# Moving 96 of 4096 score banks of an attention from ScalarE's exponential to powers on GpSimd

### What is the reference?

```python
def _L0_attn_a_ref(x, Wq, Wk, Wv, Wu, bu):      # x: (1, 4096, 256), HEADS = 16, s = 16
    q = rope(x @ Wq.T); k = rope(x @ Wk.T); v = x @ Wv.T
    ...                                          # to (b, h, t, s)
    dot = jnp.einsum('bhqd,bhkd->bhqk', q, k) / jnp.sqrt(jnp.float32(s))
    att = jax.nn.softmax(dot, axis=-1)
    out = jnp.einsum('bhqk,bhkd->bhqd', att, v)
    ...
    return out @ Wu.T + bu

x = x + _L0_attn_a_ref(_layernorm(x), ...)
x = x + _L0_ffn_ref(_layernorm(x), ...)
x = x + _L0_attn_b_ref(_layernorm(x), ...)
x = x + _L0_ffn_ref(_layernorm(x), ...)
```

### What does the change do?

In the non-causal attention, three trips of three banks in each step give up their last bank (96 banks over four groups and eight steps). ScalarE does two banks of such a trip instead of three. VectorE copies the third from PSUM to SBUF (`moved`), and GpSimd raises e to it with an elementwise power into `powers`; both have two buffers. The value matmul of that bank is taken out of its tile and becomes a tile entry of its own, placed 18 trips later, or at the step's last trip if that comes earlier. The flags that open and close an accumulation are now set per head.

```diff
+ASIDE_AT = (1, 18, 35)
+ASIDE_LAG = 18
...
-    return banks, trips, tiles
+    aside = {}
+    if not causal:
+        trip_of = [t for t, (_, n) in enumerate(trips) for _ in range(n)]
+        for s in range(QC):
+            mine = [b for b, x in enumerate(banks) if x[0] == s]
+            for at in ASIDE_AT:
+                t = next(t for t in range(trip_of[mine[0]] + at, len(trips)) if trips[t][1] == 3)
+                aside[trips[t][0] + 2] = min(t + ASIDE_LAG, trip_of[mine[-1]])
+        entries = []
+        for s, k, pieces in tiles:
+            stay = [x for x in pieces if x[0] not in aside]
+            entries.append((max(trip_of[b] for b, _ in stay), s, k, stay))
+            entries += [(aside[b], s, k, [(b, p)]) for b, p in pieces if b in aside]
+        entries.sort(key=lambda x: (x[1], x[0]))
+        tiles = [x[1:] for x in entries]
+    return banks, trips, tiles, aside
...
-    tile_trip = [max(trip_of[b] for b, _ in x[2]) for x in tiles]
+    tile_trip = [max(aside.get(b, trip_of[b]) for b, _ in x[2]) for x in tiles]
...
+            moved = [S.sb(f"moved{i}", [P, QW]) for i in range(2)]
+            powers = [S.sb(f"powers{i}", [P, QW]) for i in range(2)]
+            base = S.sb("base", [P, 1])
...                                          # TensorE, add_values
-                            at += (bank - trips[trip][0]) * QW
+                            if bank in aside:
+                                pe.wait_ge(powered, g * ASIDES + (asides.index(bank) + 2))
+                                from_ = powers[asides.index(bank) % 2][:, at:at + w]
+                            else:
+                                at += (bank - trips[trip][0]) * QW
+                                from_ = probs[trip % PROBS][:, at:at + w]
...
-                                start=(i == tiles_before[s]), stop=(i == tiles_before[s + 1] - 1))
+                                from_, start=(i == first_of_head[s, h]), stop=(i == last_of_head[s, h]))
...                                          # TensorE, before the scores of trip t
                         pe.wait_ge(exp_done, g * T + (t - DEPTH + 1))
+                        if aside_of(t - DEPTH):
+                            pe.wait_ge(copied, g * ASIDES + (asides.index(sum(trips[t - DEPTH]) - 1) + 1))
...                                          # ScalarE
+                    if aside_of(t):
+                        n -= 1
                     nc.scalar.activation(probs[t % PROBS][:, 0:n * QW], scores[t % DEPTH][:, 0:n * QW], ACT.Exp).then_inc(exp_done, 1)
...                                          # GpSimd
+                nc.gpsimd.memset(base[:, :], math.e).then_inc(powered, 1)
+                with pool.Fori(0, GROUPS) as g:
+                    for i, bank in enumerate(asides):
+                        pool.wait_ge(copied, g * ASIDES + (i + 1))
+                        pool.wait_ge(powered, g * ASIDES + (i + 1))
+                        if i >= 2:
+                            pool.wait_ge(tile_done, g * TILES + aside_used[i - 2])
+                        nc.gpsimd.tensor_tensor(powers[i % 2][:, :], base[:, :].to_broadcast([P, QW]), moved[i % 2][:, :],
+                                                ALU.pow).then_inc(powered, 1)
...                                          # VectorE, in the loop over trips
+                    if aside_of(t):
+                        i = asides.index(first + n - 1)
+                        dve.wait_ge(scores_ready, g * BANKS + (first + n))
+                        if i >= 2:
+                            dve.wait_ge(powered, g * ASIDES + i)
+                        nc.vector.tensor_copy(moved[i % 2][:, :], scores[t % DEPTH][:, (n - 1) * QW:n * QW]).then_inc(copied, 1)
```

More of the change, by code:

```diff
@@ L1 @@
+import math
 from contextlib import ExitStack
@@ L663, in attend @@
     VW = GROUP * 2 * HD
-    banks, trips, tiles = attention_plan(N, causal)
+    banks, trips, tiles, aside = attention_plan(N, causal)
+    asides = sorted(aside)
+    ASIDES = len(asides)
+    aside_of = lambda t: trips[t][0] + trips[t][1] - 1 in aside
     BANKS, T, TILES = len(banks), len(trips), len(tiles)
@@ L670, in attend @@
     trip_of = [t for t, (_, n) in enumerate(trips) for _ in range(n)]
-    tile_trip = [max(trip_of[b] for b, _ in x[2]) for x in tiles]
+    tile_trip = [max(aside.get(b, trip_of[b]) for b, _ in x[2]) for x in tiles]
     ends = [[i for i in range(TILES) if tile_trip[i] == t] for t in range(T)]
-    used_by = [max(i + 1 for i, x in enumerate(tiles) if any(trip_of[b] <= t for b, _ in x[2])) for t in range(T)]
+    used_by = [max(i + 1 for i, x in enumerate(tiles) if any(trip_of[b] <= t and b not in aside for b, _ in x[2])) for t in range(T)]
+    aside_used = [next(i + 1 for i, x in enumerate(tiles) if any(y == b for y, _ in x[2])) for b in asides]
+    of_head = lambda s, h: [i for i in range(tiles_before[s], tiles_before[s + 1]) if any(p[1] == h for _, p in tiles[i][2])]
+    first_of_head = {(s, h): of_head(s, h)[0] for s in steps for h in range(GROUP)}
+    last_of_head = {(s, h): of_head(s, h)[-1] for s in steps for h in range(GROUP)}
     def near(bank):
@@ L726, in attend @@
         inverse = S.sb("inverse", [P, 2, QW])
+        if ASIDES:
+            moved = [S.sb(f"moved{i}", [P, QW]) for i in range(2)]
+            powers = [S.sb(f"powers{i}", [P, QW]) for i in range(2)]
+            base = S.sb("base", [P, 1])
+            copied, powered = S.sem("copied"), S.sem("powered")
         scores = [S.ps(f"scores{i}", [P, TRIPS[i] * QW]) for i in range(DEPTH)]
@@ L798, in add_values @@
                                 values[:, k, h * 2 * HD:(h + 1) * 2 * HD],
-                                probs[trip % PROBS][:, at:at + w],
-                                start=(i == tiles_before[s]), stop=(i == tiles_before[s + 1] - 1))
+                                from_, start=(i == first_of_head[s, h]), stop=(i == last_of_head[s, h]))
                         last.then_inc(tile_done, 1)
@@ L840, in _ @@
             nc.gpsimd.memset(k_split[HALF + SHIFT_ROW:HALF + LAST_TERM, :, :].bitcast(F32), 1.0).then_inc(ones_ready, 1)
+            if ASIDES:
+                pool.wait_ge(ones_ready, 2)
+                nc.gpsimd.memset(base[:, :], math.e).then_inc(powered, 1)
[7 more added lines that the diff above has]
+                                                ALU.pow).then_inc(powered, 1)
         @block.vector
```

### Where does the old version spend its time?

One profiled execution on the slowest core, in us unless ns is written; L12 is line 12 of the kernel. 1 busy time (PEld: TensorE's weight loads), 2 busy tenths in 40 slices (PEclk: granted clock), 3 DMA queues, 4 the chain that ended last, 5 costly groups with the idle time before them and its releaser, 6 DMA issues. The chain is left out here.

```text
span 4063.9 us, 60981 instructions
## 1 busy us (share of the span) xinstructions
PE 3533.9 (87%) x22104; PEld 1291.1 (32%) x22104; DVE 1016.3 (25%) x2078; ACT 3056.4 (75%) x3002; POOL 299.4 (7%) x201
## 2 busy tenths in 40 slices
PE   6599999999999999999974696699999998996297
PEld 3222222222222222222223463323233232234154
DVE  6600000000000000000026434412324123136642
ACT  3399999999999999999951112499898998992011
POOL 3300000000000000000010342000000000001043
PEclk9799999999999999999987898799899998998599
DMA  5710003000120003000021344712212122014133
GB/s 175 206 28 14 14 13 61 14 14 8 35 46 8 14 14 65 9 14 14 10 73 62 93 104 147 232 22 51 50 34 54 28 43 58 14 28 136 38 100 71
DMA packets 154759, 225.13 MB, mean 55 GB/s; under 512 B 23312, under 2 KB 97680, under 8 KB 152208
## 3 DMA queue, kind: packets, MB, share of 16 engines
q1 hardware_dynamic: 142160, 204.19, 18.2%
q0 software_dynamic: 12288, 16.79, 2.5%
HBM read 127.30 MB, written 76.55 MB: 50 GB/s over the span
## 5 line engine op out<-in xcount | busy, mean ns | idle before, releaser
L836 ACT ACTIVATE a_probs<-a_scores 128x1024 f32<-128x1024 f32 (+1 forms) x1756 | 1861.6, 1469 | 35.4 <-PE a_scores L816 35.1
L796 PE MATMUL a_sums<-a_probs,a_values 128*32 128x512 f32 x8192 | 1102.5, 611 | 6.4 <-ACT a_probs L836 3.1
L836 ACT ACTIVATE b_probs<-b_scores 128x1024 f32<-128x1024 f32 (+1 forms) x908 | 967.6, 1308 | 53.5 <-DVE b_scores L872 27.5
L816 PE MATMUL a_scores<-a_q_split,a_k_split 50*128 50x512 f32 x4096 | 871.6, 462 | 80.2 <-ACT a_probs L836 41.5
L816 PEld LDWEIGHTS a_scores<-a_q_split,a_k_split 50*128 50x128 f32 x4096 | 376.2, 187 | 1026.9 <-ACT a_probs L836 857.9
L796 PE MATMUL b_sums<-b_probs,b_values 128*32 128x512 f32 (+3 forms) x4608 | 582.9, 586 | 4.0 <-ACT b_probs L836 2.0
L816 PE MATMUL b_scores<-b_q_split,b_k_split 50*128 50x512 f32 (+3 forms) x2304 | 467.9, 446 | 92.9 <-ACT b_probs L836 43.2
L858 DVE COPY a_out_sb<-a_sums 128x512 f32<-128x512 f32 x32 | 22.1, 692 | 1764.0 <-PE a_sums L796 1764.0
L816 PEld LDWEIGHTS b_scores<-b_q_split,b_k_split 50*128 50x128 f32 x2304 | 216.8, 190 | 570.1 <-ACT b_probs L836 434.6
L872 DVE TENSOR_TENSOR b_scores<-b_scores,b_band 128x256 f32<-128x256 f32 (+2 forms) x560 | 181.7, 398 | 687.8 <-PE b_scores L816 686.9
L796 PEld LDWEIGHTS a_sums<-a_probs,a_values 128*32 128x32 f32 x8192 | 161.7, 108 | 355.6 <-issue 333.6
(11 more groups left out here) (317 smaller groups left out, 2033.4 us busy)
## 6 DMA issues: line engine op xcount, KB each, us to landing
qk_parts<-a_part SPq DMA_DIRECT2D x64, 256.0 KB, 4.0
qk_parts<-b_part SPq DMA_DIRECT2D x64, 256.0 KB, 3.9
a_k_split<-qk_parts SPq DMA_DIRECT2D x96, 128.0 KB, 4.3
a_w<-in_w SPq DMA_DIRECT2D x24, 512.0 KB, 5.1
b_k_split<-qk_parts SPq DMA_DIRECT2D x96, 128.0 KB, 4.3
b_w<-in_w SPq DMA_DIRECT2D x24, 512.0 KB, 4.6
a_X<-in_x SPq DMA_DIRECT2D x16, 512.0 KB, 7.8
values<-a_v SPq DMA_DIRECT2D x8, 1024.0 KB, 4.4
```

The lines of the kernel that those rows point to most:

```text
L796: last = nc.tensor.matmul(sums[h * 2 * HD:(h + 1) * 2 * HD, lo:lo + w], values[:, k, h * 2 * HD:(h + 1) * 2 * HD], probs[trip % PROBS][:, ...
L816: last = nc.tensor.matmul(scores[t % DEPTH][:, at:at + w], k_split[head_rows(h, ROWS), h // 2, k * P:(k + 1) * P], q_split[head_rows(h, RO ...
L836: nc.scalar.activation(probs[t % PROBS][:, 0:n * QW], scores[t % DEPTH][:, 0:n * QW], ACT.Exp).then_inc(exp_done, 1)
```

### How fast was the old version?

| | |
|---|---|
| median of three runs | 4067.51 us |
| the profiled execution | 4065.7 us, span 4063.9 us |
| PE busy, whole span | 3533.9 us (87%) |
| ACT busy, whole span | 3056.4 us (75%) |
| DVE busy, whole span | 1016.3 us (25%) |
| POOL busy, whole span | 299.4 us (7%) |
| exponentials of attention a | first at 194.9 us, last starts at 2084.0 us |

### What happened to the run time?

Slower: a run takes 149.1% more time than it did.

The kernel takes 10126.88 us (median of four runs, 10124.32 to 10127.21) against 4068.93 us beside it: a ratio of 2.4912, with a 95% interval of 2.4842 to 2.4983. It is 6058 us slower, far outside the range that was forecast, 4018 to 4064 us.

What follows compares the result with a forecast made beforehand. The prediction took ScalarE to bound the first attention, with TensorE having room and GpSimd's power fitting; at most 43.6 us saved, less some 10 us of stalls, net about -33 us, gave 4035 us, range 4018 to 4064.

Steps and rivals of the forecast that it cites:

- I take the power to fit, without a row for it: GpSimd, first attention: each power of 512 elements per partition fits in about 18 us, so GpSimd stays off the path.
- the 18 us between two moved banks: GpSimd, first attention: about 17 trips of 1.06 us available for each power of 512 elements per partition.
- the way to be slower: First attention: powers over 18 us make GpSimd set the pace; at 20 us each, 1920 us, kernel near 4110; slower 0.16.
- 14 times an add of the same size: GpSimd's room per power, judged from an existing add of 1024 elements that took 2.49 us.
- ScalarE's saving: First attention: 96 banks taken off ScalarE at 0.4545 us each, worth at most 43.6 us.
- TensorE's room: First attention: TensorE needs 1690 us over 1024 rounds of 1.65 us, against ScalarE's 1862; some 170 us of room.
- 10 us for the lone heads: TensorE, first attention: local stalls where a lone head lands beside a shortened trip eat some 10 us.
- The price of a lone head itself: TensorE, first attention: a head done alone later costs up to 1 us, 96 us at worst, 1786 in all.

### Why was the prediction wrong?

**The main cause: one power of 128 x 512 elements takes 81.9 us on GpSimd.** The prediction's step that failed was "I take the power to fit, without a row for it", into the 18 us between two moved banks. 96 powers are 7864 us of work on one engine, in a stage that lasted 1890 us, and they ran back to back with 79 us of idle time between them. With a multiply of the same operands in place of the power, and all else of the change left, the instruction took 1.04 us and the kernel 4107.97 us instead of 10126.88. With the power on half the columns, and a multiply on the others, it took 41.1 us and the kernel 6259.52 us. So the cost is the power's own, 0.159 us a column: the base that is broadcast from one column is in the multiply too, and a start-up is no more than 0.3 us.

The Trainium skill, on the page "GPSIMD Engine Reference", section "Elementwise — side-by-side cycle accounting", gives about 2.6 cycles an element for a two-input operation on this engine, at 1.2 GHz. The multiply agrees, as an estimate by that page is 512 x 2.6 / 1200 = 1.11 us and 1.04 us was measured. The power took 79 times the multiply, 81.92 against 1.04 us.

**The path to the end was the one that the prediction named as the way to be slower.** It said that beyond 18 us GpSimd would set the pace and TensorE would wait at each lone head (the value work of one moved bank, done by itself later). Both happened: 498.69 of 500 us busy on GpSimd, and 5786 us of waits of TensorE. With 82.1 us from one power to the next in that reckoning, 96 x 82.1 = 7882 us in place of 1890, it gives 10060 us. So this side branch had the mechanism right, with 20 us for a power where it took four times as long; the forecast itself was built on the power being off the path. The chance given to it was too small, because an operation with no row in the trace was priced by a hope: 14 times an add of the same size was called room enough, and the power was 66 times one (half of 2.49 us).

**ScalarE's saving was about right.** At most 43.6 us was forecast. With the 96 banks off ScalarE, a multiply for the power, and the value matmuls left in their tiles, the kernel took 4037.17 us against 4064.42 beside it, 27 us less, and ScalarE's exponentials 36.8 us less.

**TensorE's room was not 170 us, and this alone was enough to turn the gain into a loss.** The prediction allowed 10 us for the lone heads, because it took TensorE to need only 1690 us without them, and 1786 at worst with them. It read the pace of an unhindered round (the scores of some banks, then the value work of a tile of four heads) from a single pair of rows, 1.65 us for four score banks; the row between those two lists three score matmuls. ScalarE takes banks in twos and threes, so the score banks between two tiles are 2, 3, 4 or 5, and the rounds differ: 1.42 us with two, 1.66 with three or four, 1.89 with five. Over the whole pattern of 28 banks TensorE needed 12.42 us in the kernel with the multiply, 1.77 us a tile or 1817 us for 1024 tiles. In this is a wait for ScalarE of 0.41 us; with every group of five at 0.89 us of scores, of three or four at 0.66 and of two at 0.43, and a tile at 1.00, the pattern is 12.1 us, and 1770 us is the lower bound. A lone head adds 0.83 us (a lone head and a tile took 1.83 us, a tile alone 1.00), 80 us for 96. The sum is 1850 to 1897 us, over the 1818 us left to ScalarE at either end, so TensorE becomes the limit. Only the upper end is above the 1862 us that ScalarE took before, so that the sum alone doesn't show a loss; the runs do. The kernel with the multiply and with lone heads was 1.2% slower than before (4107.97 us against 4061.09), and putting the heads back in their tiles brought it down by 71 us.

The price of a lone head itself, "up to 1 us", was well set. It is dear because the four heads of a tile run side by side: eight matmuls, two to a head, in 1.06 us, where one matmul of a lone head took 0.60. The Trainium skill, on the page "TensorE: Matmul & The Clock Gate", section "Part 3: Packing small matmuls — row/col tiling", says that several matmuls, each with its own tile of the array, run concurrently; the trace agrees with those eight in 1.06 us. A head taken out of its tile saves next to nothing there, since a tile of three heads still took 0.99 us, and pays again later.

**Lag and total are two separate conditions.** With one bank moved per step in place of three, GpSimd's total was 2621 us, some 730 more than the stage of 1890 us, yet the kernel took 6064.62 us, some 2000 more than before: each of 32 lone heads held TensorE for 60.7 us, the length of a power less the lag (the time between the copy of a bank and the place of its lone head in TensorE's order), and nothing behind it in that fixed order could start.

### What carries over to other kernels?

Before work is moved to an idle engine, get the time of that very operation on that engine, in a run or a row; an add is no measure for a power, and without a row the range has to be wide and the chance of the bad case large. Check two conditions: the length of one operation against the lag granted to it, and the total against the stage. When the engine that is relieved has a neighbour that is nearly as full, price the extra work over a whole period of the pattern, not by its quickest round, and keep together what runs side by side.

### What did the runs show of the hardware?

A power of e on GpSimd, both operands float32, took 0.159 us for each column of 128 partitions and 0.3 us beside that (81.917 us for 512 columns, 41.118 for 256), the same to within 0.07% in all 96 of 512 columns (81915 to 81971 ns). A multiply with the same operands took 1.04 us for 512 columns.

The stalls also brought TensorE's clock down. The mean granted clock from 700 to 1200 us was 0.62 (0.98 before the change), between the levels of 1.2 and 2.4 GHz, with TensorE busy 135.57 us of the 500. Around one wait of 57.79 us it shows directly: from 985 to 1024 us, with TensorE idle, the granted clock was 0.50, the level of 1.2 GHz; it was still 0.50 from 1024 to 1028 us, when the two matmuls of the lone head took 1.06 us each; and it was 1.00 from 1032 to 1042 us, after TensorE had worked again. In the kernel with the multiply, where TensorE hardly waited, a matmul of a lone head took 0.60 us. The lower clock slowed the value matmuls of the change (mean 670 ns, 611 before) but set little, since GpSimd stood idle for only 79 us beside its 7864 us of powers.
